# A two-layer conditional transformer on eight cores: a new order of the steps in one shared list

## The edit

Only the text `ORDER` is another. Every entry of it is still there once. Instructions, sizes, buffers and the semaphores stay; what a step waits for by the position of a weight in the list (the counts for rounding and ternary steps) follows the new positions. The diff, cut to the transfers and to the stretch around the rows of layer 1 and the first units; the remaining lines are permuted in the same way:

```diff
@@ -14,42 +14,42 @@
 ORDER = """
-load_cond0 load_x:0 load_g0 ada_c load_bcv load_qkv load_cond1 load_g1 load_x:1 load_p1 load_p0 ada0_z load_mlp load_p4 load_p5
-load_p2 ada0_T ada0_s cond_mm0 load_p3 cond_rows0 load_g2 cond_T0 ada0_B load_g3 ada0_r ln1_moments:0 cond_f0 ln1_rstd:0 abs_wa0
...
-g0:0 s_mm:1 ada2_r ada2_q ada2_mm up1:0 ada2_y load_rows ada3_z score_max:1 abs_a8 ada3_T g1:0 nbias:1 ada3_s exp:1 ada3_r
...
-ln3_moments:0 up0:1 round_r6 up1:1 ada5_y0 g0:1 tern_wi ln3_rstd:0 round_r8 g1:1 spread00 up2:1 rows00 up3:1 ln3_moments:1
-mx_a:0 round_r7 spread01 mx_b:0 ln3_rstd:1 mx_a:1 abs_wm2 z_i:0 z_f:0 sq_a:0 z_g:0 tern_wf a_rstd:0 g2:1 weight_steps am_i:0
-g3:1 am_f:0 mx_b:1 round_r9 am_g:0 round_r10 t6 down0:1 sq_a:1 scales_ifg:0 t7 round_i:0 qT_i:0 round_f:0 qT_f:0 z_i:1 z_f:1 t8
-abs_wm1 down1:1 int_i:0 am_i:1 round_g:0 rows01 a_rstd:1 z_g:1 qT_g:0 am_f:1 am_g:1 int_f:0 gelu2:1 scales_ifg:1 gate2:1 int_g:0
-negated_gn yi:0 si:0 yf:0 th:0 t9 tern_wg back:1 x3:1 yg:0 round_r11 sg:0 forget:0 ln3_moments:2 ipT_mm:0 ln3_rstd:2 round_i:1
-t10 mx_a:2 round_f:1 round_g:1 qT_i:1 t11 mx_b:2 int_i:1 fT_mm:0 sgg:0 qT_f:1 int_f:1 fT:0 scan:0 z_i:2 qT_g:1 sum3 mean3
-ln3_moments:3 yi:1 sq_a:2 ob:0 int_g:1 z_f:2 si:1 round_wm1 yf:1 ln3_rstd:3 ada5_mm1 sq_so:0 so_rstd:0 ada5_y1 yg:1 vv:0
...
+load_cond0 load_x:0 load_qkv load_g0 load_bcv load_x:1 load_cond1 scale_bq ada0_z ada_c load_g1 ada0_T ada0_s ada0_r ada0_B
+cond_mm0 ln1_moments:0 ln1_rstd:0 ln1_norm:0 cond_rows0 cond_T0 xn1T:0 cond_f0 cond_gate hT:0 abs_wa0 abs_wa1 q_mm:0 v1_mm:0
...
+load_p4 load_p5 ada1_T av_mm:0 probT:0 load_p2 ada1_s load_p3 cond_rows1 abs_wa3 ada1_r x2:0 load_rows ln1_norm:1 cond_T1 ada1_B
...
+abs_a2 ada5_T av_mm:1 abs_a11 ada5_s ada5_r abs_a9 ln2_rstd:1 ada5_B up3:0 abs_a5 abs_a4 g2:0 x2:1 g3:0 ln2_moments:1 abs_a6
+load_g3 down0:0 ada5_q abs_a7 round_r0 sum4 ln2_norm:1 down1:0 mean4 round_r1 round_r2 t0 round_r3 gelu2:0 round_r4 abs_wi t1
+round_r5 round_r6 gate2:0 round_r8 t2 back:0 t3 abs_wf t4 t5 x3:0 ada5_mm0 round_r11 ln3_moments:0 abs_wg xn2T:1 sum2 abs_wo
+h2T:1 ada5_y0 spread00 mean2 up0:1 round_r7 ln3_rstd:0 t6 mx_a:0 rows00 round_wf mx_b:0 t7 sq_a:0 round_r10 g0:1 z_i:0
+ln3_moments:1 weight_steps mx_a:1 z_f:0 up1:1 am_i:0 round_r9 g1:1 z_g:0 a_rstd:0 t8 up2:1 am_f:0 am_g:0 negated_gn g2:1 up3:1
+qT_i:0 ln3_rstd:1 scales_ifg:0 t9 mx_b:1 round_i:0 round_f:0 g3:1 z_i:1 qT_f:0 z_f:1 am_i:1 round_g:0 down0:1 round_wg int_i:0
+am_f:1 sq_a:1 abs_wm2 z_g:1 tern_wg a_rstd:1 am_g:1 t10 abs_wm1 gelu2:1 int_f:0 down1:1 sum3 round_wo scales_ifg:1 round_wi
+ln3_rstd:2 qT_g:0 tern_wi t11 spread01 int_g:0 gate2:1 round_i:1 tern_wf round_f:1 back:1 yi:0 mean3 yf:0 ada5_mm1 rows01 x3:1
+ln3_moments:2 ln3_moments:3 mx_a:2 si:0 ln3_rstd:3 th:0 forget:0 yg:0 qT_i:1 round_g:1 mx_b:2 fT_mm:0 sg:0 qT_f:1 int_i:1 sq_a:2
+ipT_mm:0 int_f:1 qT_g:1 tern_wo ada5_y1 fT:0 int_g:1 scan:0 round_wm2 a_rstd:2 yf:1 yi:1 round_wm1 mx_a:3 ob:0 spread10 z_i:2
...
```

More of the change, by code:

```diff
@@ L16 @@
 ORDER = """
-load_cond0 load_x:0 load_g0 ada_c load_bcv load_qkv load_cond1 load_g1 load_x:1 load_p1 load_p0 ada0_z load_mlp load_p4 load_p5
-load_p2 ada0_T ada0_s cond_mm0 load_p3 cond_rows0 load_g2 cond_T0 ada0_B load_g3 ada0_r ln1_moments:0 cond_f0 ln1_rstd:0 abs_wa0
-ln1_norm:0 abs_wa1 xn1T:0 cond_gate hT:0 q_mm:0 k_mm:0 rows0_copy sum0 v1_mm:0 kT:0 mean0 scale_bq v1:0 qT:0 round_wa0 v0_mm:0
-round_wa1 s_mm:0 score_max:0 nbias:0 ada0_q xb:0 v0:0 cond_mm1 exp:0 probT_mm:0 abs_wa2 tern_wa0 ln1_moments:1 ada0_y ada1_z
@@ L21 @@
-ada0_mm abs_wa3 ln1_rstd:1 sum1 ada1_T row_sums:0 tern_wa1 mean1 ada1_s probT:0 ada1_r round_wa2 ln1_norm:1 av_mm:0 x2:0 ada1_B
-cond_rows1 ada1_q xn1T:1 cond_T1 ln2_moments:0 ada1_up ln2_rstd:0 round_wa3 abs_a2 ada1_mm hT:1 cond_f1 q_mm:1 ada1_gate qT:1
-ada1_y abs_a0 v1_mm:1 ln2_norm:0 xn2T:0 h2T:0 ada2_z tern_wa2 v1:1 k_mm:1 ada2_T tern_wa3 kT:1 up0:0 ada2_s abs_a1 ada2_B abs_a3
-g0:0 s_mm:1 ada2_r ada2_q ada2_mm up1:0 ada2_y load_rows ada3_z score_max:1 abs_a8 ada3_T g1:0 nbias:1 ada3_s exp:1 ada3_r
@@ L25 @@
[L25 to L28, removed]
@@ L33 @@
-negated_gn yi:0 si:0 yf:0 th:0 t9 tern_wg back:1 x3:1 yg:0 round_r11 sg:0 forget:0 ln3_moments:2 ipT_mm:0 ln3_rstd:2 round_i:1
-t10 mx_a:2 round_f:1 round_g:1 qT_i:1 t11 mx_b:2 int_i:1 fT_mm:0 sgg:0 qT_f:1 int_f:1 fT:0 scan:0 z_i:2 qT_g:1 sum3 mean3
-ln3_moments:3 yi:1 sq_a:2 ob:0 int_g:1 z_f:2 si:1 round_wm1 yf:1 ln3_rstd:3 ada5_mm1 sq_so:0 so_rstd:0 ada5_y1 yg:1 vv:0
-round_wm2 am_i:2 th:1 am_f:2 a_rstd:2 fT_mm:1 z_g:2 sq_o:0 mx_a:3 fT:1 spread10 z_o:0 forget:1 o_rstd:0 mx_b:3 sg:1 am_o:0
-am_g:2 output_steps ipT_mm:1 quant_o:0 rows10 z_i:3 spread11 tern_wo sq_a:3 scales_ifg:2 round_o:0 a_rstd:3 scan:1 z_f:3 z_g:3
@@ L38 @@
[L38 to L49, removed]
@@ L50 @@
-round_m:3 gates1:2 silu1:2 z_u0:2 qTm_mm:3 val1:2 u1:2 int_m:3 gates0:3 silu0:3 store:1 val0:3 z_u:2 u0:3 gates1:3 val1:3 am_u:2
-sq_u:2 z_u0:3 silu1:3 u_rstd:2 u1:3 sq_u:3 z_u:3 quant_u:2 round_u:2 am_u:3 u_rstd:3 qT_u0:2 quant_u:3 round_u:3 int_u0:2
-qT_u1:2 int_u1:2 qT_u0:3 qT_u1:3 int_u1:3 y_mm:2 int_u0:3 gate_u:2 x5:2 y_mm:3 gate_u:3 store:2 x5:3 store:3
+load_cond0 load_x:0 load_qkv load_g0 load_bcv load_x:1 load_cond1 scale_bq ada0_z ada_c load_g1 ada0_T ada0_s ada0_r ada0_B
+cond_mm0 ln1_moments:0 ln1_rstd:0 ln1_norm:0 cond_rows0 cond_T0 xn1T:0 cond_f0 cond_gate hT:0 abs_wa0 abs_wa1 q_mm:0 v1_mm:0
@@ new lines @@
+rows0_copy qT:0 sum0 k_mm:0 mean0 xb:0 ln1_rstd:1 ada0_q round_wa0 v1:0 tern_wa0 ada0_mm v0_mm:0 kT:0 round_wa1 s_mm:0 cond_mm1
+ada0_y load_p1 load_p0 ada1_z score_max:0 load_mlp nbias:0 tern_wa1 ln1_moments:1 exp:0 abs_wa2 row_sums:0 v0:0 probT_mm:0
+load_p4 load_p5 ada1_T av_mm:0 probT:0 load_p2 ada1_s load_p3 cond_rows1 abs_wa3 ada1_r x2:0 load_rows ln1_norm:1 cond_T1 ada1_B
+sum1 ada1_q xn1T:1 ada1_mm ln2_moments:0 hT:1 q_mm:1 ada1_up ada1_gate abs_a0 ada1_y mean1 cond_f1 ada2_z round_wa2 ada2_T qT:1
@@ new lines @@
+v1_mm:1 tern_wa2 round_wa3 abs_a1 ada2_s ada2_r v1:1 ada2_B k_mm:1 ada2_mm ada2_q ln2_rstd:0 load_g2 v0_mm:1 ln2_norm:0 kT:1
+ada2_y s_mm:1 abs_a3 tern_wa3 ada3_z ada3_T xn2T:0 score_max:1 nbias:1 h2T:0 exp:1 ada3_s g0:0 ada3_r ada3_B up0:0 ada3_mm
+ada3_q xb:1 ada3_y probT:1 up1:0 v0:1 ada4_z row_sums:1 probT_mm:1 ada4_T up2:0 abs_a8 ada4_s ada4_r ada4_y ada5_z abs_a10 g1:0
+abs_a2 ada5_T av_mm:1 abs_a11 ada5_s ada5_r abs_a9 ln2_rstd:1 ada5_B up3:0 abs_a5 abs_a4 g2:0 x2:1 g3:0 ln2_moments:1 abs_a6
@@ new lines @@
+ipT_mm:0 int_f:1 qT_g:1 tern_wo ada5_y1 fT:0 int_g:1 scan:0 round_wm2 a_rstd:2 yf:1 yi:1 round_wm1 mx_a:3 ob:0 spread10 z_i:2
+sgg:0 th:1 sq_so:0 si:1 tern_wm1 yg:1 so_rstd:0 vv:0 z_f:2 z_g:2 am_i:2 rows10 fT_mm:1 output_steps mx_b:3 am_f:2 am_g:2 sg:1
+spread11 sq_o:0 sq_a:3 z_o:0 ipT_mm:1 o_rstd:0 fT:1 am_o:0 scales_ifg:2 forget:1 z_i:3 z_f:3 z_g:3 a_rstd:3 quant_o:0 rows11
+am_i:3 round_i:2 qT_i:2 scan:1 am_f:3 round_o:0 int_i:2 qTo_mm:0 round_f:2 ob:1 int_o:0 am_g:3 scales_ifg:3 round_g:2 qT_f:2
@@ new lines @@
+yo:0 qT_g:2 sgg:1 sq_so:1 yi:2 int_f:2 round_i:3 gate_o:0 so_rstd:1 tern_wm2 vv:1 round_f:3 int_g:2 th:2 x4:0 yf:2 qT_i:3 z_o:1
+ln4_moments:0 sq_o:1 si:2 fT:2 my_a:0 ln4_rstd:0 fT_mm:2 my_b:0 o_rstd:1 yg:2 forget:2 round_g:3 sg:2 qT_f:3 int_i:3 am_o:1
+ipT_mm:2 sq_m:0 qT_g:3 yi:3 z_m:0 quant_o:1 int_f:3 scan:2 round_o:1 int_g:3 th:3 m_rstd:0 qTo_mm:1 am_m:0 yf:3 yo:1 int_o:1
+si:3 sq_so:2 ob:2 sgg:2 gate_o:1 quant_m:0 fT_mm:3 yg:3 forget:3 x4:1 so_rstd:2 round_m:0 ln4_moments:1 qTm_mm:0 gates0:0 vv:2
@@ new lines @@
+int_m:0 fT:3 sq_o:2 ln4_rstd:1 my_a:1 val0:0 z_o:2 my_b:1 silu0:0 z_m:1 sq_m:1 sg:3 u0:0 gates1:0 m_rstd:1 am_m:1 am_o:2 val1:0
+ipT_mm:3 silu1:0 z_u0:0 o_rstd:2 quant_m:1 u1:0 round_m:1 qTm_mm:1 z_u:0 scan:3 int_m:1 sq_u:0 am_u:0 gates0:1 sgg:3 val0:1 ob:3
+silu0:1 sq_so:3 u_rstd:0 u0:1 gates1:1 so_rstd:3 quant_u:0 silu1:1 val1:1 quant_o:2 round_u:0 z_u0:1 z_o:3 u1:1 vv:3 round_o:2
+sq_o:3 qT_u0:0 z_u:1 o_rstd:3 qT_u1:0 qTo_mm:2 int_u0:0 int_u1:0 am_o:3 sq_u:1 y_mm:0 int_o:2 am_u:1 yo:2 u_rstd:1 gate_u:0
@@ new lines @@
+quant_u:1 x5:0 gate_o:2 quant_o:3 round_u:1 x4:2 ln4_rstd:2 ln4_moments:2 round_o:3 qT_u0:1 my_a:2 qTo_mm:3 int_o:3 int_u0:1
+qT_u1:1 yo:3 sq_m:2 z_m:2 int_u1:1 my_b:2 gate_o:3 y_mm:1 am_m:2 m_rstd:2 gate_u:1 quant_m:2 x5:1 ln4_moments:3 round_m:2
+int_m:2 store:1 x4:3 ln4_rstd:3 store:0 qTm_mm:2 silu0:2 my_a:3 gates0:2 z_m:3 my_b:3 val0:2 sq_m:3 silu1:2 m_rstd:3 gates1:2
+u0:2 am_m:3 quant_m:3 val1:2 z_u0:2 u_rstd:2 u1:2 round_m:3 int_m:3 qTm_mm:3 z_u:2 sq_u:2 silu0:3 am_u:2 gates0:3 val0:3 silu1:3
@@ L53 @@
+gates1:3 u0:3 quant_u:2 val1:3 z_u0:3 u_rstd:3 round_u:2 sq_u:3 u1:3 z_u:3 int_u0:2 qT_u0:2 qT_u1:2 am_u:3 int_u1:2 x5:2 y_mm:2
+quant_u:3 gate_u:2 round_u:3 int_u0:3 qT_u0:3 int_u1:3 qT_u1:3 x5:3 gate_u:3 store:2 y_mm:3 store:3
 """
```

## The computation

```
# layer 0, per sequence of 256 tokens x 256
cond = concat(t, c) @ Wc + bc                      # six rows
h = layernorm(x) * gains + shift; Q, K, V = h @ Wq, h @ Wk, h @ Wv
x = x + a1 * softmax(Q K^T / 16) @ V
x = x + a2 * gelu(gelu(h2 @ W1 + b1) @ W2 + b2)    # h2: modulated layernorm of x
# layer 1: every linear is a bitlinear
bitlinear(x, w) = act_quant(rmsnorm(x)) @ ternary(w).T  # ternary: round(w / mean|w|) cut to -1..1
h = bitlinear(silu(c), wa0); h = hgrn_mlp(h, wa1, wa2); h = bitlinear(h, wa3)
params = bitlinear(rmsnorm(h), wa4)                # wa4 is 1536 x 1536: six rows of 256
mx = layernorm(x) * (1 + sc_msa) + s_msa
i, f, g = bitlinear(mx, wi), sigmoid(bitlinear(mx, wf)), bitlinear(mx, wg)
o = scan over tokens of (f, silu(i) * (1 - f))
x = x + g_msa * bitlinear(rmsnorm(o) * silu(g), wo)
x = x + g_mlp * hgrn_mlp(layernorm(x) * (1 + sc_mlp) + s_mlp, wm1, wm2)
```

## The kernel as it stood

| what | value |
|---|---|
| median of 3 runs | 191.87 us (190.93 to 192.19) |
| span of the profiled execution, slowest core | 189.6 us |
| spans of the 8 cores | 185.1 to 189.6 us |
| busy: PE, DVE, ACT, POOL | 137.5, 119.6, 112.2, 97.4 us |
| HBM read | 26.40 MB |

### Profiler output for the unedited kernel

The page is one execution under the profiler, slowest core; times in us unless marked ns, Lnnn a source line. Parts: engine busy times, 40 slices in busy tenths (PEclk is TensorE's granted clock), DMA queues, the critical chain, the costliest instruction groups (busy, mean ns, idle before and its releaser), DMA issues.

```text
span 189.6 us, 2672 instructions; the slowest of 8 cores (185.1 to 189.6 us)
## 1 busy us (share of the span) xinstructions
PE 137.5 (72%) x779; PEld 90.4 (48%) x779; DVE 119.6 (63%) x355; ACT 112.2 (59%) x209; POOL 97.4 (51%) x177
## 2 busy tenths in 40 slices
PE   0179899878779865976999666998577746568282
PEld 0111685357648653855798443767243324212061
DVE  0120769568905765987128779978885997646931
ACT  3000441796865996791199499856777794236640
POOL 2231020244210412399958982899987696752703
PEclk9999979979969999997599996555855795555857
DMA  4999999999999992199700000000000001000001
GB/s 79 320 318 309 309 360 299 319 294 315 366 291 355 301 312 91 45 327 291 283 2 3 0 0 0 0 3 0 3 0 0 0 0 32 2 27 2 0 0 55
DMA packets 5390, 27.09 MB, mean 143 GB/s; under 512 B 640, under 2 KB 1152, under 8 KB 3712
## 3 DMA queue, kind: packets, MB, share of 16 engines
q1 hardware_dynamic: 5376, 26.92, 44.3%
HBM read 26.40 MB, written 0.52 MB: 142 GB/s over the span
## 4 chain that ended last, share of the span: by engine, by line
PE 25%; DMA 24%; POOL 18%; issue 12%; ACT 11%; DVE 7%; SPq 1%; POOLq 1%; DVEq 0%; ACTq 0%
DMA arena<-wa_dram 19%; PE bank L1641 7%; DMA arena<-Wc_dram 5%; PE bank L1589 5%; PE bank L1498 3%; POOL arena L615 3%; ACT tern_wm L680 3%; PE bank L1423 3%; POOL qa_r L590 2%; POOL arena L636 1%; POOL ln_rstd L546 1%; POOL ln_ve L544 1%; ACT arena L822 1%; PE bank L1402 1%; ACT arena L780 1%
## 5 line engine op out<-in xcount | busy, mean ns | idle before, releaser
L680 ACT ACTIVATE tern_wm<-arena 128x1536 bf16<-128x1536 f32 (+5 forms) x17 | 25.0, 1468 | 3.7 <-DMA arena<-wa_dram 2.5
L1391 PE MATMUL bank<-identh,arena 128*128 128x128 f16 x72 | 10.8, 281 | 15.4 <-ACT arena L830 10.6
L1498 PE MATMUL bank<-arena,w 128*128 128x256 f32 x64 | 19.0, 456 | 3.5 <-DMA w<-W_dram 2.4
L1498 PEld LDWEIGHTS bank<-arena,w 128*128 128x128 f32 x64 | 14.1, 229 | 6.4 <-DMA w<-W_dram 2.6
L1391 PEld LDWEIGHTS bank<-identh,arena 128*128 128x128 f16 x72 | 6.1, 121 | 22.9 <-ACT arena L830 16.3
L1641 PE MATMUL bank<-arena,feat 128*2 128x512 f32 (+1 forms) x32 | 13.5, 581 | 4.9 <-DMA arena<-Wc_dram 4.9
L1589 PE MATMUL bank<-tern_wm,arena 128*128 128x512 bf16 x32 | 13.7, 564 | 3.2 <-ACT arena L838 1.5
L1507 PE MATMUL bank<-arena,w 128*128 128x256 f32 x64 | 14.5, 383 | 0.0
L531 POOL TENSOR_SCALAR ada_ve_b<-ada_ss_b 128x2 f32<-128x2 f32 x6 | 1.1, 191 | 25.0 <-DVE ada_ss_b L1283 25.0
L558 POOL TENSOR_TENSOR ln_ve<-ln_mv,eps_ln 128x2 f32<-128x2 f32 x4 | 1.5, 364 | 22.6 <-DVE ln_mv L898 22.6
L1189 DVE TENSOR_REDUCE absum<-arena 128x1 f32<-128x1536 f32 (+1 forms) x5 | 10.9, 2172 | 3.1 <-DMA arena<-wa_dram 3.1
(11 more groups left out here) (202 smaller groups left out, 384.3 us busy)
## 6 DMA issues: line engine op xcount, KB each, us to landing
arena<-wa_dram SPq DMA_DIRECT2D x7, 1536.0 KB, 21.4
arena<-Wc_dram SPq DMA_DIRECT2D x2, 1536.0 KB, 15.2
w<-W_dram SPq DMA_DIRECT2D x2, 1024.0 KB, 18.5
arena<-wm_dram SPq DMA_DIRECT2D x1, 2048.0 KB, 14.9
arena<-wa_dram SPq DMA_DIRECT2D x1, 1792.0 KB, 15.4
rows<-rows_dram SPq DMA_DIRECT2D x1, 1280.0 KB, 17.5
arena<-wm_dram SPq DMA_DIRECT2D x1, 1024.0 KB, 6.6
arena<-wa_dram SPq DMA_DIRECT2D x1, 896.0 KB, 23.2
```

Of the source, the lines that this page charges most:

```text
L680: sc.activation(weight_junk[:, 2 * H * C - size:2 * H * C], x, ACT.Abs, accum_out=absum[:, j:j + 1]).then_inc(s["absum_act"], 1)
L1391: last = te.transpose(unit_bank(b, which).bitcast(f16)[:, a * P:(a + 1) * P], zh[:, (first + a) * P:(first + a + 1) * P, 0], identh[:, :])
L1498: last = te.matmul(bank[3 - q % 2][:, m * S:(m + 1) * S], w1[:, k, (2 * q + m) * P:(2 * q + m + 1) * P], h2T[:, k, :], start=k == 0, stop= ...
```

## Forecast, written ahead of the run

Transfers bound the first stretch to about 71 us, order the second; four units share GpSimd and VectorE in the third. Overlapping -1 and -4, tail near +0: about -4.9 of 191.87, giving 187.0 us, range 182.0 to 192.5.

## Timing with the edit

The edit cost 3.3% of the run time.

With the new order the kernel takes 197.88 us (median of 4 runs, 197.46 to 198.16) against 191.94 us (190.93 to 192.19): a ratio of 1.0328 with a 95% interval of 1.0294 to 1.0363. The forecast was 187.0 us. The spans of the eight cores were 185.1 to 189.6 us before and 192.8 to 195.9 us after. Run again beside the experiments, the kernel before took 191.98 and 192.04 us. All medians here count every execution; without the few that fell in a slower state none of them would move by more than 0.2 us.

A forecast was written before the change was run, and what follows sets the result against it.

The forecast's parts named there:

- wa4 should land as before: First stretch, transfers: rounding of wa1 may come up to 1 us later, but slack covers it, so wa4's landing does not move.
- The way to the first product is about 1 us shorter: Before the first product with wa4 (84.82): the second sequence's x2 sum no longer stands behind the last absolute sum, about -1 us.
- Spreading ahead of the MLP lets unit 0 start 6 to 8 us earlier: Second stretch, TensorE: spreading goes ahead of two MLP steps (5.84 us), so unit 0 starts its modulation 6 to 8 us earlier.
- 4 us of it remain at the first product with wi: Unit 0's first product with wi (112.41) keeps 4 us, standing behind the second sequence's MLP and rounding wi; x3 also some 4 us earlier.
- The units go on in much the same pattern, near +0: Third stretch: four units share GpSimd and VectorE much as before, so the head start reaches the end; tail near +0.
- The strongest way to the other side: New interleaving makes GpSimd and VectorE wait on one unit while another is ready, ending near 195 us; slower by over 1%: 0.14.

## Afterwards

### Why the prediction was wrong

The forecast was 187.0 us and faster; the kernel took 197.88 us against 191.94. The main cause is a collision of two engines, a term that the forecast's sum put at nothing because it never looked at it. The new order begins two long rounding steps of wa4 (128 x 1536 values each) on GpSimd at 82.01 us, back to back until 91.35, and a small scaling on VectorE, two instructions of 0.35 us, is due at 83.15. They took 4.18 and 4.24 us and ended at 91.49. VectorE walks its list in order, so the ternary cuts of wa4 behind the scaling, the product with wa4, and all of layer 1 waited: the product started at 93.50 instead of 84.82, on every core 15.4 us behind the means of wa4 instead of 7.4. With the two rounding steps on ScalarE and the order otherwise the new one, the scaling took 0.61 us and the kernel 193.39 us, 4.5 us less. The same edit in the old order gave nothing (192.98 against 191.98 us). Putting one of the rounding steps into the same place of the old order made the scaling 4.68 us long and the kernel 195.73 us. With the scaling itself on ScalarE the four ternary cuts behind it were held instead (9.73 us in place of 1.95), and the kernel took 198.87 us.

The Trainium skill, page "SBUF — State Buffer", section "SBUF: two separate sides", says that GpSimd shares a pair of ports with those VectorE operations that run in a two-port mode, or that have two inputs in SBUF while GpSimd reads there, as an exclusive lock: whichever starts first has it for its whole instruction, and the other blocks. The trace agrees: the first scaling ended at 87.33 us, 0.14 us behind the first rounding step (87.19), and the second at 91.49, 0.14 us behind the second (91.35). In which mode the scaling ran, no run here shows.

Step by step:

- **"wa4 should land as before": right.** The sum of its last piece started at 73.94 us (74.03 before). The later issue of the next pieces, 32.09 against 31.67 us, cost nothing there.
- **"The way to the first product is about 1 us shorter": wrong.** The forecast looked at VectorE alone. On TensorE the sum over partitions now stood behind half of an MLP product, and the means of wa4 began at 78.15 us on the slowest core instead of 77.39. Over the eight cores the median is 76.1 against 76.3 us: no gain.
- **"Spreading ahead of the MLP lets unit 0 start 6 to 8 us earlier": right in kind, drowned by the collision, its size not settled.** The rows ready at 90.3 us and spread from 96.01 gave 5.7 us, and 6.7 with the 1 us above; the 8 had no row. In the new order the first modulation came at 100.57 us, 2.1 us later than before. With the two rounding steps on ScalarE it came 3.8 us earlier, counted from the means of wa4 (97.98 - 80.73 against 98.45 - 77.39). There TensorE reached the spreading not when its rows were ready (91.5) but at 94.13, since another sum over partitions stood ahead of it, and that waited 2.31 us for ScalarE, which had just run the two rounding steps given to it (about 3.1 us). Without that wait, which the run's own edit made, the head start would be about 6 us, an estimate from 3.8 and 2.31. Another 1.4 us went because the spreading ran at half the clock (2.91 us instead of 1.50), which the forecast did not have.
- **"4 us of it remain at the first product with wi": wrong.** No row gave the 4 us. With the two rounding steps on ScalarE that product came 35.1 us behind the means of wa4, and 35.0 us before. It stands behind the MLP of the second sequence and the rounding of wi, as the forecast itself said; those moved too little. The x3 of the second sequence did come 2.5 us earlier (116.00 - 80.73 against 115.15 - 77.39), not 4. With the old order behind that point and the two rounding steps on ScalarE, the new order up to it was worth 1.4 us (191.62 against 192.98 for the old order throughout).
- **"The units go on in much the same pattern, near +0": wrong.** With the two rounding steps on ScalarE and the new first part in front, the new order of the units took 1.8 us more than the old one (193.39 against 191.62). One place of it: the forget gate's product of unit 1 stands late in VectorE's list, and TensorE waits 4.9 us for it (5.3 us in the kernel after, 0.25 us before). VectorE was also busy 6.8 us longer with the same instructions (124.8 against 118.0 us); what that cost was not taken apart. Behind the old first part the new order cost 4.8 us (197.74 against 192.98), but there the last rounding and cutting of wa4 fell into the units, and TensorE waited 3.48 us for it, which it does in neither order alone.
- **The strongest way to the other side** was named as GpSimd and VectorE waiting on one unit while another is ready, ending near 195 us. Waits of that kind exist and are within the smaller part, the 1.8 us. The larger one, two engines holding each other up, was not named, and the chance of slower, 0.14, was too low for a change of every engine's order at once.

The medians add up along the path of edits: rounding on ScalarE in the old order +1.0 (191.98 to 192.98), the new first part -1.4 (191.62), the new order of the units +1.8 (193.39), the two rounding steps back on GpSimd +4.5 (197.88), together +5.9 us. Each step carries some tenths of a microsecond of spread, and the parts don't act alone: the last step takes work off ScalarE as well as bringing the collision back, and the same new order of the units cost 4.8 us behind the old first part. Which other entries of the new tail cost time was not taken apart.

### What to carry to other kernels

When an order is changed, look on GpSimd's and VectorE's lists for what will now run at the same time, not only at what each waits for: a step of 0.35 us that meets a long GpSimd step can cost what is left of the long step, here 4.2 us, and all that stands behind it in order pays. In a profile this shows as busy time that grows with unchanged instructions, not as waiting. A long GpSimd step belongs where VectorE waits anyway (from 91 to 98 us in the kernel before), on another engine, or in smaller pieces, which was not tried. A gain in the middle counts only up to the next step that stands behind something else; follow one late step to what releases it before its head start is put into the sum.

### What the runs showed of the hardware

- A VectorE scaling of 128 x 256 values from and to SBUF took 0.35 us alone and 4.24 us beside a GpSimd `TENSOR_SCALAR` of 128 x 1536 values (4.16 us). With two such GpSimd steps queued, two VectorE instructions took 8.34 us on all eight cores: one passed between the two steps, the other had to wait for the second. With the scaling on ScalarE, cuts of 128 x 1536 values from int16 to bf16 were held in the same way (9.73 us for four instead of 1.95).
- It works the other way too. The first of the two rounding steps took 5.17 us instead of 4.16, with a VectorE rounding of 1.01 us begun at 82.22 beside it. In the kernel before, two GpSimd normalisations of 128 x 256, 1.10 us as a pair after the change, took 2.51 us at 82.76 while VectorE rounded and cut wa4. Not every VectorE step is held. In the old order with one rounding step moved forward, a reciprocal of 128 x 4 took its usual 0.18 us at 84.95 beside that step. In the kernel before, a reduction of 128 x 256 took its 0.42 us at 108.83 beside the other one, while a step on 128 x 3 values with two inputs, right behind it at 109.36, took 2.71 us (0.15 us with that rounding step on ScalarE).
- TensorE's clock was at half around the spreading in the new order. After standing still for 9.88 us TensorE was granted half the clock from 91.5 to 99.6 us, and the twelve matmuls of the spreading took 2.93 us instead of 1.50. This is not a cost of the collision: with the two rounding steps on ScalarE TensorE stood still for only 2.15 us, up to 86.40, and the clock was at half all the same from 86.4 to 99.6 us (0.50), with the spreading at 2.91 us. The windows of the new order and then of the kernel before (the figure behind the counts is the granted clock):

```profile
83.00:91.50 8.50, 0.00 (x0) 0.00 (x0) 8.50 (x4) 5.13 (x10) 8.34 (x2) 0.74 0.37 146
91.50:96.50 5.00, 4.11 (x82) 3.74 (x82) 3.83 (x13) 0.00 (x0) 0.77 (x2) 0.50 0.01 3
96.50:99.60 3.10, 3.10 (x16) 3.06 (x15) 2.06 (x8) 1.02 (x2) 2.16 (x1) 0.50 0.00 0
```

```profile
95.90:97.60 1.70, 1.70 (x16) 1.65 (x15) 0.00 (x0) 1.34 (x4) 1.54 (x5) 1.00 0.00 0
```

Half the clock is 1.2 GHz and the whole 2.4 GHz; the work ahead of the spreading before the change was two MLP steps without a gap.
